# Layer one's linear part spread over 57 pieces of the adjacency matrix, its scaled rows made four pieces sooner, two product triples for every piece

## The chip, the cores and the metric

The kernel runs on one core of a Trainium2 chip. The metric is the device time of one execution in microseconds (us), as the median of several runs. Five engines work side by side and meet at semaphores: TensorE (PE in the rows, its weight loads PEld), VectorE (DVE), ScalarE (ACT), GpSimd (POOL), and SyncE (SP), which here only issues the DMAs.

## What is computed

Four graph layers run one after another on x (4096 x 128, f32) and a symmetric 0/1 matrix adj (4096 x 4096, f32, 67 MB). After each layer the row is added to its input and normalized. Only the first layer is touched by the change:

```
deg  = sum(adj + I, axis=1);  dinv = deg ** -0.5
h    = x @ W.T + b                       # the linear part, 4096 x 128
h    = (h - mean(h, axis=0)) / (std(h, axis=0, ddof=1) + 1e-6)
x    = layernorm(x + dinv[:, None] * ((adj + I) @ (dinv[:, None] * h)))
```

The layers after it (a softmax over neighbours, a distance-weighted sum, a graph convolution with a state-space scan) use x and adj again, and their code is the same in both kernels.

## The kernel before

All of it happens in `front()`. adj is read once, in 128 pieces of 128 rows x 1024 columns (512 KB each, `NPIECES`), four to a band of 128 rows. SyncE issues piece p into one of six slots as soon as the piece six before it has been read by VectorE (`q_rdy`) and ScalarE (`bits_sum`). For every piece p:

- VectorE turns it into bf16 zeros and ones (`binary`, line 659), into one of two buffers.
- ScalarE sums its bits for the degrees (line 580).
- TensorE transposes it, eight 128x128 blocks, into one of two PSUM banks (line 500).
- One engine casts the bank to fp8 into the big buffer `big`, where the whole transposed adj stays: ScalarE for `p % 4 == 1` (line 588), VectorE otherwise (line 730).

All engines run their own list in a fixed order. In VectorE's turn for piece p stand `binary(p + 1)`, then the cast of p (which waits until TensorE has transposed p), then whatever else is tied to p. `binary(p + 2)` waits for the transposes of p, and TensorE's transposes of p wait for the cast of p - 2. So TensorE and VectorE can be about one piece apart and no more.

Other work is tied to pieces by number:

- **Statistics, pieces 0 to 10.** `x_turned(g)` transposes 512 rows of x (line 422), `raw_linear(g)` multiplies them by W (line 433), VectorE's `raw_stats(g)` takes mean and variance (line 663). There are eight groups g of 512 rows.
- **Scaled linear part.** `scaled_weights()` after piece `WS_AT` = 13 turns the scaled weights. Then `linear(g)`, one for each of the pieces 14 to 21, makes h: a product of a row of ones with the bias (line 451, f32, contraction over one row), and four 128-column products with the x block as weights (line 454, f32). `lin_in` copies the result out one piece later, on ScalarE for even g and VectorE for odd g.
- **Scaled rows.** When band group g (16 pieces) is complete, h is scaled by dinv and split into three bf16 parts, z1: `degrees`, `z_mul`, `z_res`, `z_lo` on VectorE (lines 692 to 711) and `z_hi`, `z_mid` on ScalarE (lines 556 and 560), at 18, 20, 22, 24 and 21, 23 pieces past 16g.
- **Product triples.** `entry(g, k, jb)` is one triple: three products of a 128-row part of z1 with 512 columns of adj, summed in the bank of column block k (line 476). Blocks on the diagonal (line 471) have a 128-column product with the identity in each part (line 473), which adds I. 168 triples can start during the load. The table `in_load` gives, for group g, at most two per piece from piece 16g + 26 on, and one in every third piece. 126 fit in; the other 42 and the 88 triples of the last groups run after the last piece, in `after`.

A group's triples wait for its z1 parts and its casts. When all triples of a column block are done, ScalarE, TensorE, VectorE and GpSimd finish layer one for its rows, and layer two begins.

Of the kernel before, what the change touches and what calls it, by code (L numbers as in the profile page):

```python
# [20 lines left out]
CH = 512  # L21
# [41 lines left out]
def build(nc, x, adj, W0, b0, Hv, W2, B2, gcn_w, gcn_b, ln_g, ln_b, w_in, conv_w, conv_b, w_xp,  # L63
          w_dt, b_dt, A_log, D_skip, w_out, out):
    with ExitStack() as ctx:
# [211 lines left out]
        WS_AT = 13  # L277
        adj_t = adj.rearrange("(t p) j -> t p j", p=P)

        ENTRY_FROM = 26  # L280
        DEG_AT, MUL_AT, HI_AT, RES_AT, MID_AT, LO_AT = 18, 20, 21, 22, 23, 24

        def evicts_on_act(p):

            return p % 4 == 1
# [26 lines left out]
        def front():  # L312
            with nc.Block() as block:  # L313
# [102 lines left out]
                def _(pe):  # L416
# [43 lines left out]
                    def entry(g, k, jb):  # L460

                        if g > ready[0]:
# [3 lines left out]
                            pe.wait_ge(at_dve, evicts_dve(16 * g + 15))  # L466
                        for part in range(3):
# [24 lines left out]
                    for p in range(NPIECES):  # L492
# [60 lines left out]
                def _(act):  # L553
# [8 lines left out]
                    def lin_in(g):  # L562
                        if g % 2 == 0:
                            act.wait_ge(lin_ps, g + 1)
                            nc.scalar.copy(lin_at[g], bank[3][:, :]).then_inc(lin_act, 1)
# [8 lines left out]
                    for p in range(NPIECES):  # L574
                        if p < NC and p % 2 == 0:
                            act.wait_ge(p_tp, p + 1)
                            nc.scalar.copy(xT0[:, p * CH:(p + 1) * CH], bank[3][:, :]).then_inc(xT_act, 1)
# [12 lines left out]
                        if WS_AT + 2 <= p < WS_AT + 2 + NC:  # L590
                            lin_in(p - WS_AT - 2)
                        for g in range(NC - 1):
                            if p == 16 * g + HI_AT:
                                z_hi(g)
                            if p == 16 * g + MID_AT:
# [54 lines left out]
                def _(dve):  # L650
# [33 lines left out]
                    def lin_in(g):  # L684
                        if g % 2 == 1:
                            dve.wait_ge(lin_ps, g + 1)
                            nc.vector.tensor_copy(lin_at[g], bank[4][:, :]).then_inc(lin_dve, 1)
# [30 lines left out]
                    for p in range(NPIECES):  # L718
                        if p + 1 < NPIECES:
                            binary(p + 1)  # L720
                        if p < NC and p % 2 == 1:
                            dve.wait_ge(p_tp, p + 1)
# [1411 lines left out]
```

## Time and profile before

| | before |
|---|---|
| median of 3 runs | 1149.91 us (1149.82 to 1151.16) |
| profiled execution: its own time / its span | 1151.3 / 1149.6 us |
| PE busy | 1011.1 us (88%) |
| DVE busy | 823.0 us (72%) |
| ACT busy | 590.8 us (51%) |
| POOL busy | 555.0 us (48%) |
| read of adj: first cast to bf16 to the last triple tied to a piece | 13.2 to 262.8 us of the span |
| remaining triples and the end of layer one's products | 262.8 to 357.2 us |

In the timeline's rows the columns are start and duration in us, engine, line, operation, tile written <- tiles read, and in square brackets the idle time before with what ended it. In a table by windows the columns are the stretch and its length, the busy time of PE, PEld, DVE, ACT and POOL with the number of instructions in brackets, the granted clock, the share of the DMA engines and GB/s. A row counts as busy from start to end of an instruction, and two neighbours can overlap a little; the distance between starts is what an instruction costs when its engine is full. TensorE's granted clock (PEclk) is 1.00 at 2.4 GHz and 0.50 at 1.2 GHz.

### The profile page before, as it was taken

How to read it: one execution, taken by the hardware profiler on the slowest of the kernel's cores; microseconds unless marked ns; L12 is line 12 of the kernel's file. 1: busy time of each engine (PE TensorE's matmuls, PEld its weight loads, DVE VectorE, ACT ScalarE, POOL GpSimd, SP SyncE). 2: the span in 40 equal slices, each digit the busy share in tenths (PEclk: the TensorE clock that was granted, in tenths of full speed). 3: DMA queues.
4: the chain of work that ended last, by engine and by line, in shares of the span. 5: the costliest groups of instructions: out<-in, count | busy, mean ns of one | idle time of the engine just before them, and what ended most of it. 6: DMA issues, size and time to landing. Idle time of an engine off the chain costs nothing.

```text
span 1149.6 us, 14512 instructions
## 1 busy us (share of the span) xinstructions
PE 1011.1 (88%) x4814; PEld 513.8 (45%) x4814; DVE 823.0 (72%) x1408; ACT 590.8 (51%) x1206; POOL 555.0 (48%) x551
## 2 busy tenths in 40 slices
PE   4786789999989999999977899999999999887573
PEld 3454455554445555554433343544444443433231
DVE  4768998992087654443117797898989899898984
ACT  3557777881034111111155657676666767666531
POOL 0000000000021010000019899999999999999993
PEclk9676799999999999999998999999999999998887
DMA  8748888980000000000213344343444344444431
GB/s 279 248 150 291 289 294 290 312 282 1 1 1 10 1 1 1 1 1 1 92 49 100 124 124 157 124 145 118 147 150 139 132 134 142 130 145 132 147 128 47
DMA packets 65680, 145.38 MB, mean 126 GB/s; under 512 B 8889, under 2 KB 13761, under 8 KB 65473
## 3 DMA queue, kind: packets, MB, share of 16 engines
q1 hardware_dynamic: 65600, 144.41, 38.4%
q8 instruction: 39, 0.64, 0.2%
q14 instruction: 41, 0.33, 0.1%
HBM read 139.67 MB, written 4.72 MB: 126 GB/s over the span
## 4 chain that ended last, share of the span: by engine, by line
PE 27%; POOL 11%; issue 8%; DVE 4%; ACT 1%; DVEq 0%; POOLq 0%; ACTq 0%
PE bank L1668 12%; PE bank L906 8%; POOL z L1820 6%; PE bank L1638 3%; POOL z L1828 2%; POOL xs L1820 1%; DVE bank L1867 1%; PE bank L1653 1%; PE bank L1679 1%; PE bank L1644 1%; POOL xs L1828 1%; DVE z L1867 1%; POOL big L1804 1%; DVE z L1874 0%; POOL mst L1794 0%
## 5 line engine op out<-in xcount | busy, mean ns | idle before, releaser
L1668 PE MATMUL bank<-z,ident 128*128 128x512 f32 x368 | 185.6, 638 | 32.6 <-DVE z L1874 25.7
L1820 POOL TENSOR_TENSOR z<-big 128x512 f32<-128x512 f32 x152 | 189.6, 1282 | 0.6 <-PE bank L1668 0.2
L906 PE MATMUL bank<-big,z 128*128 128x512 fp8e4 x768 | 173.3, 379 | 1.0 <-PEq L313 1.0
L525 PE MATMUL bank<-z,big 128*128 128x388 bf16 x1024 | 169.5, 327 | 0.4 <-DVE z L818 0.4
L476 PE MATMUL bank<-big,z 128*128 128x512 fp8e4 x672 | 161.5, 386 | 0.2 <-DVE big L730 0.2
L1778 ACT ACTIVATE bank<-big,alog 128x512 f32<-128x512 f32 x224 | 145.6, 685 | 19.6 <-DVE z L1848 10.7
L580 ACT ACTIVATE z<-z 128x1024 f32<-128x1024 uint32 x128 | 134.7, 1054 | 39.4 <-DVE q_mem L659 39.1
L1867 DVE TENSOR_TENSOR_SCAN bank<-bank,state,z 128x512 f32<-128x512 f32 x94 | 116.5, 1280 | 29.3 <-POOL z L1820 11.7
L730 DVE CAST big<-bank 128x1024 fp8e4<-128x1024 bf16 x96 | 117.1, 1221 | 27.3 <-PE bank L500 26.0
L525 PEld LDWEIGHTS bank<-z,big 128*128 128x128 fp8e4 x1024 | 99.1, 97 | 70.4 <-issue 0.7
L1668 PEld LDWEIGHTS bank<-z,ident 128*128 128x128 f32 x368 | 71.8, 202 | 127.1 <-issue 59.1
L500 PE MATMUL bank<-ident_bf,q_mem 128*128 128x128 bf16 x1024 | 91.1, 242 | 39.7 <-DVE q_mem L659 39.1
L1867 DVE TENSOR_TENSOR_SCAN z<-bank,state,z 128x512 f32<-128x512 f32 x90 | 110.5, 1269 | 13.4 <-issue 5.7
L906 PEld LDWEIGHTS bank<-big,z 128*128 128x128 bf16 x768 | 73.8, 98 | 98.8 <-issue 18.5
L1828 POOL TENSOR_TENSOR z<-z,big 128x512 f32<-128x512 f32 x90 | 112.9, 1282 | 3.5 <-ACT state L1760 3.3
L390 POOL TENSOR_TENSOR dinv<-deg,neg_half 128x4 f32<-128x4 f32 x8 | 10.7, 1343 | 212.9 <-DVE deg L695 212.9
L500 PEld LDWEIGHTS bank<-ident_bf,q_mem 128*128 128x128 bf16 x1024 | 73.9, 109 | 73.1 <-DVE q_mem L659 56.9
L476 PEld LDWEIGHTS bank<-big,z 128*128 128x128 bf16 x672 | 64.1, 100 | 64.7 <-issue 4.4
L1820 POOL TENSOR_TENSOR xs<-big 128x512 f32<-128x512 f32 x72 | 90.1, 1284 | 0.2
L659 DVE TENSOR_SCALAR q_mem<-z 128x1024 bf16<-128x1024 f32 x128 | 85.4, 685 | 3.4 <-PE bank L500 2.5
L1668 PE MATMUL bank<-xs,ident 128*128 128x512 f32 x144 | 73.3, 636 | 11.0 <-DVE xs L1874 10.7
L410 POOL TENSOR_TENSOR st_b<-miss,neg_half 128x4 f32<-128x4 f32 x8 | 8.1, 1015 | 141.0 <-DVE miss L885 141.0
(238 smaller groups left out, 1324.4 us busy)
## 6 DMA issues: line engine op xcount, KB each, us to landing
z<-in_adj_dram SPq DMA_DIRECT2D x128, 512.0 KB, 4.9
big<-bc_rows SPq DMA_DIRECT2D x256, 256.0 KB, 3.5
x_rows<-xs SPq DMA_DIRECT2D x1, 2048.0 KB, 9.0
xs<-x_rows SPq DMA_DIRECT2D x8, 256.0 KB, 3.8
out_dram<-q_mem SPq DMA_DIRECT2D x8, 256.0 KB, 3.2
z<-in_L_gnn_conv_w_dram SPq DMA_DIRECT2D x1, 512.0 KB, 4.4
bc_rows<-big SPq DMA_DIRECT2D x7, 64.0 KB, 3.1
win<-in_L_gnn_w_in_dram SPq DMA_DIRECT2D x1, 256.0 KB, 2.7
```

The costliest lines, as they stand in the source:

```text
L476: last = nc.tensor.matmul(acc(k)[:, :], z, at8[:, 4 * k:4 * k + 4, jb, :], start=(jb == 0 and part == 0), stop=(jb == T - 1 and part == 2))
L500: last = nc.tensor.transpose(bank[p % 2][:, :].bitcast(BF16)[:, b * P:(b + 1) * P], q01[:, p % 2, b * P:(b + 1) * P], ident_bf[:, :])
L525: last = nc.tensor.matmul(row_bank(r)[:, 0:ZW], at8[:, r, jb, :], z2[:, jb, 0:ZW], start=(jb == 0), stop=(jb == T - 1))
L580: nc.scalar.activation(a, a.bitcast(U32), ACT.Copy, scale=2.0 ** -23, accum_out=miss[:, p:p + 1]).then_inc(bits_sum, 1)
L659: nc.vector.tensor_scalar(q01[:, p % 2, :], a, 1.0, None, ALU.is_equal).then_inc(q_rdy, 1)
L730: nc.vector.tensor_copy(big[:, p * PW:(p + 1) * PW], bank[p % 2][:, :].bitcast(BF16), saturate=False)\
L906: last = nc.tensor.matmul(l3_bank(k)[:, :], z1[:, jb, part * D:(part + 1) * D], at8[:, 4 * k:4 * k + 4, jb, :], start=(i == 0), stop=(i == ...
L1668: nc.tensor.matmul(Y[h][:, :], ident[:, :], w_pairs[pair(t)][h], start=first_of_chunk(t), stop=last_of_chunk(t)).then_inc(m["summed"], 1)
L1778: nc.scalar.activation(decay(t, h)[:, :], own(c)["dt"][h], ACT.Exp, scale=Aneg[:, h, n:n + 1])\
L1820: nc.gpsimd.tensor_tensor(w_pairs[pair(t)][h], own(c)["dtu"][h], bs[t % BUFS], ALU.mult)\
L1828: nc.gpsimd.tensor_tensor(w, w, cs_[s % BUFS], ALU.mult).then_inc(m["prod_p"], 1)
L1867: nc.vector.tensor_tensor_scan(w if is_pool(t) else dA, dA, w, state[:, h, n:n + 1], ALU.mult, ALU.add)\
```

## The change

Everything changed lies in how work is tied to pieces:

- `raw_linear(g)` stands at piece 2g + 1 and `x_turned(g)` at piece 2g, so the statistics take 16 pieces rather than 9.
- `scaled_weights()` moves from piece 13 to 20. `linear(g)` stands at piece 21 + 5g (21, 26, 31, 36, 41, 46, 51, 56) rather than 14 + g, and uses banks 5 and 6.
- The scaled rows of group g are made at 16, 17, 18, 19, 19, 20 pieces past 16g (eight later for g = 0).
- The triples of group g start at piece 16g + 22 (30 for g = 0), and every piece takes two. 148 triples fit in the load rather than 126, and 20 rather than 42 are left for the time behind it.
- ScalarE casts for `p % 10 in (1, 4, 7)`: 39 pieces rather than 32.

No instruction is added or removed but for the 7 casts that change engine.

```
-        WS_AT = 13
+        WS_AT, LIN_EVERY = 20, 5
-        ENTRY_FROM = 26
-        DEG_AT, MUL_AT, HI_AT, RES_AT, MID_AT, LO_AT = 18, 20, 21, 22, 23, 24
+        ENTRY_FROM = 22
+        DEG_AT, MUL_AT, HI_AT, RES_AT, MID_AT, LO_AT = 16, 17, 18, 19, 19, 20
+        def piece(g, at):
+            return 16 * g + at + (0 if g else 8)
         def evicts_on_act(p):
-            return p % 4 == 1
+            return p % 10 in (1, 4, 7)
...
-            quota = 2 if p % 3 else 1
-            now = [e for e in queue[:quota] if p >= 16 * e[0] + ENTRY_FROM]
+            quota = 2
+            now = [e for e in queue[:quota] if p >= piece(e[0], ENTRY_FROM)]
...
+                            pe.wait_ge(raw_read, NC)
...
-                        b = bank[3 + g % 2]
+                        b = bank[5 + g % 2]
...
+                            if g == 3:
+                                pe.wait_ge(lin_act, NC // 2)
+                                pe.wait_ge(lin_dve, NC // 2)
...
-                        if p < NC:
-                            x_turned(p)
-                        if 1 <= p < 1 + NC:
-                            raw_linear(p - 1)
+                        if p < 2 * NC:
+                            if p % 2 == 0:
+                                x_turned(p // 2)
+                            else:
+                                raw_linear(p // 2)
                         if p == WS_AT:
                             scaled_weights()
-                        if WS_AT + 1 <= p < WS_AT + 1 + NC:
-                            linear(p - WS_AT - 1)
+                        for g in range(NC):
+                            if p == WS_AT + 1 + LIN_EVERY * g:
+                                linear(g)
```

ScalarE's and VectorE's lists (`lin_in`, `raw_stats`, `spread`, the copies of x) are moved to match.

TensorE at the first linear parts. L438 and L439 are `scaled_weights()`, L500 the transposes of a piece (x8), L451 and L454 one `linear(g)`. Before:

```order
L438 MATMUL bank<-ident,big 128x128
L439 MATMUL bank<-ident,bcol 1x128
L500 MATMUL bank<-ident_bf,q_mem 128x128 x8
L451 MATMUL bank<-big,ones_f 128x512
L454 MATMUL bank<-big 128x128 x4
L500 MATMUL bank<-ident_bf,q_mem 128x128 x8
```

The same place of the changed kernel, where L443 and L444 are `scaled_weights()`, L509 the transposes, L457 and L460 `linear(g)`:

```order
L443 MATMUL bank<-ident,big 128x128
L444 MATMUL bank<-ident,bcol 1x128
L509 MATMUL bank<-ident_bf,q_mem 128x128 x8
L457 MATMUL bank<-big,ones_f 128x512
L460 MATMUL bank<-big 128x128 x4
L509 MATMUL bank<-ident_bf,q_mem 128x128 x40
L457 MATMUL bank<-big,ones_f 128x512
L460 MATMUL bank<-big 128x128 x4
```

Between two linear parts stand the transposes of five pieces now, and of one before.

TensorE where the triples of group 2 begin, with the bank that each row writes (bank2 to bank4 hold the sums). Before, from the last transposes ahead of them:

```order
L500 MATMUL bank0<-ident_bf,q_mem 128x128 x8
L476 MATMUL bank2<-big,z1 128x512 x6
L500 MATMUL bank1<-ident_bf,q_mem 128x128 x8
L476 MATMUL bank2<-big,z1 128x512 x6
L500 MATMUL bank0<-ident_bf,q_mem 128x128 x8
L476 MATMUL bank3<-big,z1 128x512 x3
L500 MATMUL bank1<-ident_bf,q_mem 128x128 x8
```

The same triples in the changed kernel, where L485 is the product's line:

```order
L509 MATMUL bank0<-ident_bf,q_mem 128x128 x8
L485 MATMUL bank2<-big,z1 128x512 x6
L509 MATMUL bank1<-ident_bf,q_mem 128x128 x8
L485 MATMUL bank2<-big,z1 128x512 x6
L509 MATMUL bank0<-ident_bf,q_mem 128x128 x8
L457 MATMUL bank6<-big,ones_f 128x512
L460 MATMUL bank6<-big 128x128 x4
L485 MATMUL bank3<-big,z1 128x512 x6
```

The third piece has two triples rather than one, and the last linear part (piece 56) stands ahead of them.

VectorE behind the first linear part, with what each row waits for. L672 is `binary`, L744 the cast, L694 and L695 copy the turned weights; the changed kernel from piece 20's cast on:

```order
L744 CAST big<-bank 128x1024 [waits q_tp]
L694 COPY big<-bank 128x128 [waits ws_tp]
L695 COPY big<-bank 1x128
L672 TENSOR_SCALAR q_mem<-z 128x1024 [waits q_tp,landed4]
L672 TENSOR_SCALAR q_mem<-z 128x1024 [waits q_tp,landed5]
L744 CAST big<-bank 128x1024 [waits q_tp]
```

Before, the first linear part's place on VectorE (L659 is `binary`, L730 the cast, L687 the copy of a linear part):

```order
L659 TENSOR_SCALAR q_mem<-z 128x1024 [waits q_tp,landed3]
L730 CAST big<-bank 128x1024 [waits q_tp]
L659 TENSOR_SCALAR q_mem<-z 128x1024 [waits q_tp,landed4]
L730 CAST big<-bank 128x1024 [waits q_tp]
L659 TENSOR_SCALAR q_mem<-z 128x1024 [waits q_tp,landed5]
L730 CAST big<-bank 128x1024 [waits q_tp]
L687 COPY big<-bank 128x512 [waits lin_ps]
```

In the changed kernel a piece that ScalarE casts (21) is the one that carries the first linear part, so two `binary` rows follow each other and then comes a cast that waits for the transposes behind the linear part.

## Rows read from the trace of the kernel before

**Rows 1.** Windows from binary 0 to 22, 38, 54, 70, 86; then load's end, `after`

```profile
13.20:73.30 60.10, 50.58 (x295) 33.08 (x296) 43.94 (x67) 33.95 (x57) 2.28 (x2) 0.77 0.71 230
73.30:104.30 31.00, 19.10 (x168) 13.60 (x165) 26.90 (x40) 23.48 (x40) 1.39 (x1) 0.71 0.79 259
104.30:133.20 28.90, 21.01 (x176) 14.16 (x176) 26.16 (x35) 22.59 (x39) 1.39 (x1) 0.74 0.86 285
133.20:161.90 28.70, 24.23 (x199) 15.64 (x200) 25.86 (x35) 22.43 (x39) 1.39 (x1) 0.80 0.87 287
161.90:191.10 29.20, 23.72 (x190) 14.06 (x188) 25.91 (x35) 22.50 (x39) 1.39 (x1) 0.88 0.87 291
191.10:262.80 71.70, 67.81 (x572) 39.50 (x570) 68.52 (x90) 59.35 (x101) 2.78 (x2) 1.00 0.82 281
262.80:357.20 94.40, 90.45 (x454) 42.99 (x454) 32.05 (x152) 17.41 (x39) 12.84 (x30) 1.00 0.00 1
```

**Rows 2.** Waits of VectorE, 13.2 to 262.8 us: total us, times, longest us

```profile
DVE big L730 <- PE bank L500: 26.0, 28, 4.1
```

**Rows 3.** Timeline of VectorE where one piece (53) is cast by ScalarE

```profile
138.55 0.68 DVE L659 TENSOR_SCALAR q_mem<-z 128x1024 bf16<-128x1024 f32 x1
139.15 1.22 DVE L730 CAST big<-bank 128x1024 fp8e4<-128x1024 bf16 x1
140.28 0.68 DVE L711 TENSOR_TENSOR z<-big,z 128x512 bf16<-128x512 f32 x1
140.88 1.29 DVE L659 TENSOR_SCALAR q_mem<-z 128x1024 bf16<-128x1024 f32 x2
142.70 1.23 DVE L730 CAST big<-bank 128x1024 fp8e4<-128x1024 bf16 x1 [0.53 <-PE bank L500]
```

**Rows 4.** Timeline of TensorE, linear parts 2 and 5, with the next one's start

```profile
55.88 2.07 PE L451 MATMUL bank<-big,ones_f 1*128 1x512 f32 x2
57.88 2.08 PE L454 MATMUL bank<-big 128*128 128x128 f32 x8
59.74 1.06 PE L500 MATMUL bank<-ident_bf,q_mem 128*128 128x128 bf16 x8
60.74 2.07 PE L451 MATMUL bank<-big,ones_f 1*128 1x512 f32 x2
...
68.35 1.12 PE L451 MATMUL bank<-big,ones_f 1*128 1x512 f32 x2
69.41 1.16 PE L454 MATMUL bank<-big 128*128 128x128 f32 x8
70.40 0.61 PE L500 MATMUL bank<-ident_bf,q_mem 128*128 128x128 bf16 x8
70.94 1.12 PE L451 MATMUL bank<-big,ones_f 1*128 1x512 f32 x2
```

**Rows 5.** Timeline of TensorE, first triples of group 3, then the full rate

```profile
169.96 1.04 PE L500 MATMUL bank<-ident_bf,q_mem 128*128 128x128 bf16 x8 [1.72 <-DVE q_mem L659]
170.78 2.77 PE L476 MATMUL bank<-big,z 128*128 128x512 fp8e4 x6
173.34 1.06 PE L500 MATMUL bank<-ident_bf,q_mem 128*128 128x128 bf16 x8
...
177.09 0.61 PE L500 MATMUL bank<-ident_bf,q_mem 128*128 128x128 bf16 x8
177.54 1.46 PE L476 MATMUL bank<-big,z 128*128 128x512 fp8e4 x6
178.83 0.61 PE L500 MATMUL bank<-ident_bf,q_mem 128*128 128x128 bf16 x8
```

**Rows 6.** Windows between changes of the granted clock (linear parts; linear parts; transposes alone)

```profile
38.70:66.00 27.30, 23.83 (x101) 15.37 (x101) 13.99 (x26) 12.46 (x22) 0.87 (x1) 0.50 0.57 175
66.00:79.60 13.60, 10.93 (x86) 7.36 (x86) 11.29 (x18) 7.91 (x14) 1.41 (x1) 1.00 0.51 162
130.80:144.50 13.70, 7.86 (x53) 5.53 (x54) 12.64 (x17) 11.02 (x20) 0.00 (x0) 0.50 0.88 299
```

More of the change, by code:

```diff
@@ L564, in lin_in @@
                             act.wait_ge(lin_ps, g + 1)
-                            nc.scalar.copy(lin_at[g], bank[3][:, :]).then_inc(lin_act, 1)
+                            nc.scalar.copy(lin_at[g], bank[5][:, :]).then_inc(lin_act, 1)
                     def norm(k):
@@ L574, in _ @@
                     for p in range(NPIECES):
-                        if p < NC and p % 2 == 0:
-                            act.wait_ge(p_tp, p + 1)
-                            nc.scalar.copy(xT0[:, p * CH:(p + 1) * CH], bank[3][:, :]).then_inc(xT_act, 1)
+                        if p < 2 * NC and p % 4 == 0:
+                            g = p // 2
+                            act.wait_ge(p_tp, g + 1)
+                            nc.scalar.copy(xT0[:, g * CH:(g + 1) * CH], bank[3][:, :]).then_inc(xT_act, 1)
                         a = slots[p % len(slots)]
@@ L589, in _ @@
                                 .then_inc(at_act, 1)
-                        if WS_AT + 2 <= p < WS_AT + 2 + NC:
-                            lin_in(p - WS_AT - 2)
+                        for g in range(NC):
+                            if p == WS_AT + 2 + LIN_EVERY * g:
+                                lin_in(g)
                         for g in range(NC - 1):
-                            if p == 16 * g + HI_AT:
+                            if p == piece(g, HI_AT):
                                 z_hi(g)
-                            if p == 16 * g + MID_AT:
+                            if p == piece(g, MID_AT):
                                 z_mid(g)
@@ L686, in lin_in @@
                             dve.wait_ge(lin_ps, g + 1)
-                            nc.vector.tensor_copy(lin_at[g], bank[4][:, :]).then_inc(lin_dve, 1)
+                            nc.vector.tensor_copy(lin_at[g], bank[6][:, :]).then_inc(lin_dve, 1)
                     def degrees(g):
@@ L720, in _ @@
                             binary(p + 1)
-                        if p < NC and p % 2 == 1:
-                            dve.wait_ge(p_tp, p + 1)
-                            nc.vector.tensor_copy(xT0[:, p * CH:(p + 1) * CH], bank[4][:, :]).then_inc(xT_dve, 1)
+                        if p < 2 * NC and p % 4 == 2:
+                            g = p // 2
+                            dve.wait_ge(p_tp, g + 1)
+                            nc.vector.tensor_copy(xT0[:, g * CH:(g + 1) * CH], bank[4][:, :]).then_inc(xT_dve, 1)
                         if not evicts_on_act(p):
@@ L731, in _ @@
                                 .then_inc(at_dve, 1)
-                        if 2 <= p < 2 + NC:
-                            raw_stats(p - 2)
-                        if p == 2 + NC:
+                        if 2 <= p < 2 + 2 * NC and p % 2 == 0:
+                            raw_stats(p // 2 - 1)
+                        if p == 1 + 2 * NC:
                             spread()
@@ L739, in _ @@
                             weights_in()
-                        if WS_AT + 2 <= p < WS_AT + 2 + NC:
-                            lin_in(p - WS_AT - 2)
+                        for g in range(NC):
+                            if p == WS_AT + 2 + LIN_EVERY * g:
+                                lin_in(g)
                         if p == 34:
@@ L748, in _ @@
                             for at, do in ((DEG_AT, degrees), (MUL_AT, z_mul), (RES_AT, z_res), (LO_AT, z_lo)):
-                                if p == 16 * g + at:
+                                if p == piece(g, at):
                                     do(g)
```

## The prediction

> **What bounds the kernel now.** I read the busy table by windows first, cut where VectorE starts `binary` for pieces 0, 22, 38, 54, 70 and 86. In every stretch of the load VectorE is the fullest engine: 26.2 of 28.9 us, 25.9 of 28.7, 68.5 of 71.7 [rows 1]. The DMAs move 285 to 291 GB/s there at a share of 0.86 to 0.87, so they follow rather than lead. Then the waits of VectorE: all but a few us of its idle time is the cast waiting for TensorE's transposes, 26.0 us in 28 waits, the longest 4.1 [rows 2]. The first stretch holds most of it, 60.1 - 43.9 = 16.2 us idle. The others have 4.1, 2.7, 2.8, 3.3 and 3.2. Behind the load only TensorE counts: 90.5 of 94.4 us busy, VectorE 32 [rows 1]. So the load costs VectorE's work plus the waits that TensorE gives it, and the time behind it costs TensorE's triples.
>
> **Prices.** From VectorE's timeline, start to start [rows 3]: a `binary` 0.60 us, a cast 1.13, a step of the scaled rows 0.60. I price the copies of x and of the linear parts at 0.60 too (same width in elements, an estimate). Where ScalarE casts a piece, VectorE does only the `binary` and then waits 0.53 for the transposes. TensorE [rows 4, 5]: a linear part with a piece's transposes takes 4.86 us at clock 0.50 (55.88 to 60.74) and 2.59 at 1.00 (68.35 to 70.94). A piece with two triples takes 3.38 us at 0.50 (169.96 to 173.34) and 1.74 at 1.00, of which the transposes are 0.45 and each of six products 0.215. A diagonal triple has three 128-column products more, at 0.45 / 8 = 0.056 each 0.17 us.
>
> VectorE cannot get more than a piece ahead. A linear part at half clock therefore costs it 4.86 - 1.13 - 0.60 = 3.1 us of waiting, and 4.86 - 0.60 = 4.3 where ScalarE casts that piece, since VectorE then has less to do meanwhile. The longest wait of 4.1 is of that kind [rows 2]. At full clock it is 0.9 and 2.0.
>
> **The clock.** The granted clock is 0.50 over 38.7 to 66.0, in which five linear parts run, and 1.00 over the rest of them; it is 0.50 over 130.8 to 144.5, where the pieces have transposes and no triples [rows 6]. So pieces without triples are at half clock soon after they begin, and each group's first triples start there [rows 5]. The changed kernel has linear parts alone at pieces 21, 26, 36 and 51, amid transposes: I take half clock. Parts 31 and 46 come one and three pieces behind triples: a value midway. Parts 41 and 56 lie inside runs of triples: full clock.
>
> The Trainium skill, TensorE: Matmul & The Clock Gate, "HAM oscillation — how this bites in real kernels", says that an array which keeps pausing between groups of matmuls is throttled again each time and that every group begins cold. The trace agrees (0.50 before each group's triples), and it speaks against this change, which takes eight linear parts that stand in a row and sets them apart. By a full clock throughout, the sum below would be some 11 us lower; that is a rival.
>
> **Part by part**, against the profiled execution, 1151.3 us (span 1149.6; 1.4 over the median of 1149.9).
>
> *Pieces 0 to 21.* Leaving the stretch on VectorE: three copies of linear parts (1.8), two of group 0's steps (1.2), one cast (1.1). Busy 43.9 - 4.1 = 39.8. The idle 16.2 shrinks to about 3, as no linear part is left in it (1.6 at the start, the rest 0.5 waits). 42.8 against 60.1: **-17.3**. The statistics spread over 16 pieces keep VectorE's work; a pair of pieces gives TensorE about 2.5 us at full clock (an estimate: two pieces' transposes at 0.45, the four of x no more than that, the product with W like line 451's two rows, 1.1) beside some 3.7 of VectorE, so I cost it at nothing; at half clock it would be about 5 us a pair, and up to 5 us in all.
>
> *Pieces 22 to 37.* Busy 26.9 - 1.1 (a cast) + 2.4 (four more steps of the scaled rows, which all come earlier) + 0.6 (a copy) = 28.8. Waits: part 21 (ScalarE casts) 4.2, part 26 3.1, piece 30 with two triples at half clock 3.38 - 1.73 = 1.7, piece 31 with linear part and triples between 3.3 and 6.8, I take 5.0, part 36 with one step of the scaled rows beside it 2.5, ScalarE's other casts 1.5. 46.8 against 31.0: **+15.8**.
>
> *Pieces 38 to 53.* Six pieces with two triples are TensorE's: 3.4 + 2.3 for the first two while the clock rises, 1.74, 2.13 + 1.74 with linear part 41, 2 x 1.74, diagonals 0.7: 15.5. Then ten pieces of VectorE: ten `binary`, seven casts, 3.0 of other steps = 16.9, and waits 1.7 (part 46), 3.6 (part 51, cast by ScalarE, one step beside it), 0.8. 38.5 against 28.9: **+9.6**.
>
> *Pieces 54 to 69.* Ten of TensorE: 3.4 + 2.3 + 2.13 + 8 x 1.74 + 0.7 = 22.4; six of VectorE 11.3. 33.7 against 28.7: **+5.0**. Before, 5/3 triples a piece made TensorE 1.53 us, less than VectorE's 1.6; two make 1.74, more than the 1.4 that VectorE now needs (0.60 + 0.7 x 1.13). The runs of triples are TensorE's from here on, and the casts moved to ScalarE save nothing in them.
>
> *Pieces 70 to 85.* 3.4 + 2.3 + 12 x 1.74 + 0.7 = 27.2 and 2.8 for the last two: 30.0 against 29.2: **+0.8**.
>
> *Pieces 86 to 127.* 42 x 1.74 + 8 x 0.17 = 74.4, 1.0 where group steps bunch on VectorE, 0.9 from `binary` to transposes: 76.3 against 71.7: **+4.6**.
>
> *Behind the load.* 22 triples fewer, 66 x 0.215 = 14.2, and four diagonals 0.7: **-14.9**. This stretch is TensorE's, and z1 of group 7 is needed only some 30 us into it, so it counts in full. What follows is moved as a block.
>
> ScalarE's seven more casts (no more than VectorE's 1.2 us each, an estimate) are hidden: it is busy 59 of 71.7 us, and has 34 of 60 in the first stretch [rows 1]; without that cover they would cost up to 8. Its two steps at the same piece number (19) wait for VectorE between them, a us or so a group; TensorE needs its casts two pieces later. The new waits for `raw_read`, `lin_act` and `lin_dve` are met long before. SyncE's list keeps its order, and a piece is issued by what ScalarE and VectorE have read, so transfers follow them.
>
> Sum: -17.3 + 15.8 + 9.6 + 5.0 + 0.8 + 4.6 - 14.9 = **+3.6**, so 1154.9 profiled and 1153.5 as a median. The unknown costs are the clock at four linear parts (-9 if full), at 31 and 46 (±2.5), in the statistics (0 to +5) and the rise at each run of triples (±1 each).
>
> **Rivals.**
>
> *The clock stays full.* If linear parts five pieces apart keep it at 1.00, the four half-clock parts save 2.27 each and 31 and 46 another 2.3: -11.4, the sum is -7.8, 1142. For it: the clock did rise amid linear parts at 66.0 [rows 6]. Against: with parts 0 to 3 back to back it stayed at 0.50 from 38.7 on, and transposes alone leave it there too. It decides if the linear parts of pieces 21, 26, 36 and 51 take 2.1 rather than 4 us.
>
> *The waits overlap more than I add.* I charge some 45 us of waits to pieces 22 to 85. A tenth of that too much puts the sum at -1: no change, 1149.
>
> *Handshakes and the statistics at half clock.* ScalarE stands in `z_mid` while VectorE casts, its casts come late, TensorE waits for a bank once a group (7 x 0.7), and the first 16 pieces lose 3: +8 more, 1161.
>
> **Chances.** Forecast (slower by 2.3 to 8 us) 0.40; full clock 0.28; overlap 0.17; handshakes 0.15. What this kernel's measurement can tell from no change is about 0.2%, 2.3 us. Faster 0.30 (full clock and a little of overlap), same 0.18, slower 0.52. The likeliest case alone has 1152 to 1159; the range of 1141 to 1164 takes in the other cases but for the tails.
>
> **What would show it.** Piece 22's `binary` near 56 us rather than 73; piece 86's near 205 rather than 191; the last triple tied to a piece near 281; the time behind the load near 79.5 us. Single linear parts with 2.1 us rows for their second half; VectorE's waits for transposes near 50 us in place of 26. The prediction is wrong if the load ends before 275 us, or if the clock is 1.00 at those parts.

## The result, and the profile after

The changed kernel is faster: 1142.2 us as a median of five runs (1141.5 to 1148.0) against 1150.5, ratio 0.9942 with a 95% interval of 0.9917 to 0.9968 (a ratio is worked out from all runs, so it can differ a little from that of the medians). In a second lot of eleven runs it was 1141.6 against 1150.4, ratio 0.9924 (0.9893 to 0.9955). I had forecast 1153.5 and "slower". The time is that of my rival with the full clock, but the four linear parts on which it rests ran at half clock all the same.

The profiled execution is the slowest of the first five, 1148.0 us (span 1145.9); that of the second lot, called the repeat here, is a usual one, 1142.0 us (span 1140.0).

The page's busy line and granted clock of the profiled execution of the changed kernel:

```profile
PE 1014.1 (88%) x4814; PEld 515.3 (45%) x4814; DVE 816.7 (71%) x1401; ACT 596.4 (52%) x1213; POOL 555.0 (48%) x551
...
PEclk9857789999999999999988999999999999898797
```

The same windows as [rows 1], cut at the same pieces, of the changed kernel (stretch and length, busy PE, PEld, DVE, ACT, POOL, clock, DMA share, GB/s):

```profile
13.20:56.50 43.30, 28.17 (x227) 17.80 (x227) 39.61 (x59) 32.60 (x55) 0.87 (x1) 0.94 0.90 309
56.50:98.60 42.10, 34.85 (x182) 22.85 (x182) 28.08 (x45) 24.92 (x42) 2.80 (x2) 0.54 0.60 196
98.60:132.70 34.10, 29.01 (x219) 19.68 (x217) 26.31 (x36) 25.06 (x43) 1.39 (x1) 0.80 0.79 262
132.70:163.40 30.70, 25.94 (x210) 16.25 (x210) 25.54 (x35) 22.66 (x38) 1.39 (x1) 0.89 0.77 248
163.40:192.80 29.40, 27.53 (x224) 16.67 (x224) 25.03 (x34) 21.72 (x37) 1.39 (x1) 0.94 0.87 294
192.80:272.10 79.30, 76.93 (x615) 44.92 (x614) 66.46 (x89) 62.82 (x106) 3.79 (x3) 0.98 0.75 253
272.10:351.90 79.80, 76.06 (x381) 36.23 (x381) 32.30 (x151) 18.12 (x41) 11.83 (x29) 1.00 0.00 1
```

And one row of the repeat, pieces 22 to 37, the only stretch in which the two executions lie more than 2 us apart:

```profile
58.20:94.00 35.80, 28.17 (x181) 19.03 (x181) 27.93 (x46) 24.87 (x42) 2.79 (x2) 0.69 0.70 230
```

Beside the forecast, in us:

| pieces | before | forecast | profiled | repeat |
|---|---|---|---|---|
| 0 to 21 | 60.1 | 42.8 | 43.3 | 44.9 |
| 22 to 37 | 31.0 | 46.8 | 42.1 | 35.8 |
| 38 to 53 | 28.9 | 38.5 | 34.1 | 34.2 |
| 54 to 69 | 28.7 | 33.7 | 30.7 | 29.5 |
| 70 to 85 | 29.2 | 30.0 | 29.4 | 29.5 |
| 86 to 127 | 71.7 | 76.3 | 79.3 | 79.1 |
| behind the load | 94.4 | 79.5 | 79.8 | 79.8 |

The first 22 pieces and the time behind the load came out as summed. The middle did not: between pieces 22 and 69 I had charged 119.0 us, and it took 106.9 and 99.5. VectorE's busy time there is near what I had (28.1 against 28.8 in the first of them); the waits are fewer.

VectorE's and ScalarE's largest waits during the load of the changed kernel, profiled execution (total, times, longest):

```profile
DVE big L744 <- PE bank L509: 33.1, 23, 7.2
...
ACT z L592 <- DVE q_mem L672: 26.4, 33, 4.6
ACT big L600 <- PE bank L509: 20.8, 24, 2.6
```

VectorE waits 33.1 us for transposes, of which one wait of 7.2 is a bit of bad luck (below), against 26.0 before [rows 2]. In the repeat it is 26.9 in 21 waits with 3.8 as the longest. These rows count the waits in front of a cast; those in front of a `binary`, for the same transposes, are 5.4 us in the profiled execution, 4.0 in the repeat and 2.5 before. So the repeat has 30.9 us of both kinds and the kernel before 28.5: about the same, where I had forecast some 50. ScalarE's casts now wait 20.8 us for TensorE, before 10.8: part of the waiting has gone to the engine that has time for it.

### The profile page after: what moved, and what is told of

Same layout as the page of the kernel before. It is cut to its first block, busy times and chain, and to the rows that moved or that the text cites. A ratio compares the mean times of both kernels' runs of the same rounds, so it can differ in the third digit from the quotient of the medians.

```text
span 1145.9 us, 14514 instructions
## 1 busy us (share of the span) xinstructions
PE 1014.1 (88%) x4814; PEld 515.3 (45%) x4814; DVE 816.7 (71%) x1401; ACT 596.4 (52%) x1213; POOL 555.0 (48%) x551
## 4 chain that ended last, share of the span: by engine, by line
PE 27%; issue 9%; POOL 8%; DVE 7%; ACT 1%; DVEq 0%; POOLq 0%; ACTq 0%
PE bank L1683 13%; PE bank L921 8%; POOL z L1835 4%; PE bank L1653 3%; DVE bank L1882 2%; POOL z L1843 1%; DVE z L1882 1%; PE bank L1668 1%; POOL xs L1835 1%; PE bank L1694 1%; PE bank L1659 1%; POOL xs L1843 1%; DVE z L1889 1%; DVE bn L1848 1%; DVE xs L1882 0%
## 5 line engine op out<-in xcount | busy, mean ns | idle before, releaser
L1683 PE MATMUL bank<-z,ident 128*128 128x512 f32 x368 | 189.4, 649 | 35.4 <-DVE z L1889 28.9
L485 PE MATMUL bank<-big,z 128*128 128x512 fp8e4 x672 | 160.2, 386 | 0.0
L744 DVE CAST big<-bank 128x1024 fp8e4<-128x1024 bf16 x89 | 108.7, 1221 | 34.0 <-PE bank L509 33.1
L1683 PEld LDWEIGHTS bank<-z,ident 128*128 128x128 f32 x368 | 72.4, 204 | 130.6 <-issue 58.2
L509 PE MATMUL bank<-ident_bf,q_mem 128*128 128x128 bf16 x1024 | 89.3, 240 | 34.2 <-DVE q_mem L672 29.5
L395 POOL TENSOR_TENSOR dinv<-deg,neg_half 128x4 f32<-128x4 f32 x8 | 10.8, 1345 | 210.2 <-DVE deg L708 210.2
L509 PEld LDWEIGHTS bank<-ident_bf,q_mem 128*128 128x128 bf16 x1024 | 73.5, 108 | 65.4 <-DVE q_mem L672 48.1
L485 PEld LDWEIGHTS bank<-big,z 128*128 128x128 bf16 x672 | 64.2, 100 | 65.4 <-issue 4.1
L672 DVE TENSOR_SCALAR q_mem<-z 128x1024 bf16<-128x1024 f32 x128 | 87.0, 685 | 6.4 <-PE bank L509 5.4
```

The lines of the kernel that those rows point to most:

```text
L485: last = nc.tensor.matmul(acc(k)[:, :], z, at8[:, 4 * k:4 * k + 4, jb, :], start=(jb == 0 and part == 0), stop=(jb == T - 1 and part == 2))
L509: last = nc.tensor.transpose(bank[p % 2][:, :].bitcast(BF16)[:, b * P:(b + 1) * P], q01[:, p % 2, b * P:(b + 1) * P], ident_bf[:, :])
L672: nc.vector.tensor_scalar(q01[:, p % 2, :], a, 1.0, None, ALU.is_equal).then_inc(q_rdy, 1)
L744: nc.vector.tensor_copy(big[:, p * PW:(p + 1) * PW], bank[p % 2][:, :].bitcast(BF16), saturate=False)\
L1683: nc.tensor.matmul(Y[h][:, :], ident[:, :], w_pairs[pair(t)][h], start=first_of_chunk(t), stop=last_of_chunk(t)).then_inc(m["summed"], 1)
```

## The experiments

Each run is an edit of the changed kernel unless it says "the kernel before". Ratios are to the kernel before on the same chip. The runs stand on four chips (medians of the kernel before 1149.6 to 1150.4 us), so a difference of two medians from different chips is good to about 1 us beside their own spread; the comparisons by casts (old casts, 2, 4, 7 and 0, 4, 8, against the changed kernel) are all on one chip.

| run | median us | ratio | 95% interval |
|---|---|---|---|
| changed kernel, repeat | 1141.6 | 0.9924 | 0.9893 to 0.9955 |
| before, new casts only | 1142.4 | 0.9938 | 0.9918 to 0.9958 |
| before, spread only | 1153.4 | 1.0030 | 1.0018 to 1.0043 |
| spread, new casts | 1143.5 | 0.9927 | 0.9896 to 0.9959 |
| spread, tighter steps | 1159.6 | 1.0074 | 1.0049 to 1.0099 |
| changed, old casts | 1157.0 | 1.0052 | 1.0029 to 1.0075 |
| changed, old triples | 1148.7 | 0.9983 | 0.9970 to 0.9997 |
| changed, linear parts in a row | 1140.2 | 0.9927 | 0.9902 to 0.9952 |
| changed, casts at 0, 4, 8 | 1148.3 | 0.9967 | 0.9944 to 0.9989 |
| changed, casts at 2, 4, 7 | 1137.3 | 0.9876 | 0.9840 to 0.9912 |
| changed, quarters | 1139.2 | 0.9905 | 0.9888 to 0.9921 |
| changed, unused products | 1135.6 | 0.9876 | 0.9857 to 0.9896 |
| unused products, casts at 2, 4, 7 | 1133.0 | 0.9844 | 0.9819 to 0.9869 |
| unused products, quarters | 1138.2 | 0.9879 | 0.9838 to 0.9920 |
| unused products, in a row | 1138.8 | 0.9884 | 0.9835 to 0.9933 |

**The changed kernel again.** No edit.

> The changed kernel once more, to have it on the same chip as the kernels beside it. Its five runs ran from 1141.5 to 1148.0 us, with mean granted clocks of 0.950 to 0.939, the slower the lower the clock. If the phase of the clock makes these differences, this lot spreads again by some 5 us and the order by clock is kept. Ratio to the kernel before 0.992 to 0.995.

Measured 1141.6 us, nine runs from 1140.7 to 1144.3 and two at 1148.7 and 1149.3. In the first lot the mean clocks were 0.939 (1148.0), 0.946 (1145.4 and 1142.1), 0.948 (1142.2) and 0.950 (1141.5), and in this lot the two at 1149 have 0.941. So the slowest runs do have less clock. The two profiled executions show where the clock differed. TensorE in the profiled execution around the linear part of piece 31:

```profile
79.78 1.06 PE L509 MATMUL bank<-ident_bf,q_mem 128*128 128x128 bf16 x8
80.77 2.07 PE L457 MATMUL bank<-big,ones_f 1*128 1x512 f32 x2
82.78 2.08 PE L460 MATMUL bank<-big 128*128 128x128 f32 x8
...
87.84 1.37 PE L509 MATMUL bank<-ident_bf,q_mem 128*128 128x128 bf16 x16
```

The same place in the repeat:

```profile
79.50 0.61 PE L509 MATMUL bank<-ident_bf,q_mem 128*128 128x128 bf16 x8
80.04 1.12 PE L457 MATMUL bank<-big,ones_f 1*128 1x512 f32 x2
81.09 1.16 PE L460 MATMUL bank<-big 128*128 128x128 f32 x8
...
83.71 1.06 PE L509 MATMUL bank<-ident_bf,q_mem 128*128 128x128 bf16 x16
```

Between the transposes of pieces 31 and 32 lie a linear part and two diagonal triples: 8.06 us at half clock (79.78 to 87.84) and 4.21 with the linear part at full. VectorE waits 1.79 and 7.16 us around this place in the profiled execution and 2.94 in the repeat: 6.0 us, as much as lies between the two executions.

**Who casts which piece.** Three edits of one line:

```
-            return p % 10 in (1, 4, 7)
+            return p % 4 == 1            # old casts: 32
+            return p % 10 in (2, 4, 7)   # 39 casts, one right behind every linear part
+            return p % 10 in (0, 4, 8)   # 38 casts, none at or right behind one
```

> The changed kernel with only the casts put back (ScalarE casts for p % 4 == 1, 32 pieces). Theory A (a linear part costs VectorE little where ScalarE casts the piece behind it): pieces 26, 36, 46, 56 lose that neighbour (27, 37, 47, 57 are cast by ScalarE only in the changed kernel; here 57 and 37 are, 27 and 47 are not), and VectorE has 7 casts of 1.13 us more: 3 to 6 us slower than the changed kernel, about 1147. Theory B (the casts save nothing, since TensorE has the runs of triples, and the clock did it): within 2 us of the changed kernel.

> The changed kernel with ScalarE's casts at p % 10 in (2, 4, 7): as many casts, but every linear part (21, 26, 31, ...) now has a piece cast by ScalarE right behind it. Theory A: the waits behind linear parts 21, 31, 51 (3.8 us and more in the changed kernel) fall to about 1 us each, 3 to 8 us faster than the changed kernel. Theory B: no difference beyond 2 us, as the number of casts and TensorE's work are the same.

> The changed kernel with ScalarE's casts at p % 10 in (0, 4, 8): 38 casts, and no linear part has a piece cast by ScalarE at it or right behind it. Theory A: every linear part at half clock costs VectorE about 3.1 us of waiting, as I had summed, 3 to 6 us slower than the changed kernel. Theory B: no difference beyond 2 us.

Measured 1157.0, 1137.3 and 1148.3 us against 1141.6: +15.3, -4.3 and +6.7. Number and total work of the casts are nearly the same in the last two, so it is their place. The linear parts' clocks are the same in both profiled executions (21, 26, 36 and 51 at half, the others at full, but 31 rises only in its first row with 0, 4, 8). Theory B falls, and theory A holds in direction, though the old casts cost far more than its 3 to 6 us. The waits of VectorE for transposes tell the two placings apart. With casts at 2, 4, 7:

```profile
DVE big L744 <- PE bank L509: 17.7, 21, 1.3
...
DVE q_mem L672 <- PE bank L509: 9.9, 9, 2.8
```

With casts at 0, 4, 8:

```profile
DVE big L744 <- PE bank L509: 37.6, 32, 3.3
...
DVE q_mem L672 <- PE bank L509: 1.0, 4, 0.3
```

The longest wait of a cast is 1.3 us in the first of them, but part of the waiting is then in front of `binary`. Both kinds together are 27.6 us against 38.6: 11.0 less, and that is the distance between the two times. From binary 22 to binary 38, with four of the parts, it is 33.7 us against 40.7. (ScalarE's waits in `z_mid` differ as well, 6.0 against 13.7 us, so not all of it need be the linear parts.)

With the old casts the price is not the casts' work alone either. The profiled executions are 13.0 us apart. From binary 22 to binary 86 it is 141.3 us against the repeat's 128.9, with the same linear parts at half clock, and from 86 to 127 74.4 against 75.4: all of it lies ahead of piece 86. Seven casts more are 7.9 us, and VectorE's waits for GpSimd's power of the degrees (line 714) are 7.4 us against 2.9.

The mechanism behind a linear part is to be seen in the changed kernel's own trace. VectorE behind the linear parts of piece 21 (cast by ScalarE; piece 22 by VectorE) and piece 26 (cast by VectorE; piece 27 by ScalarE), both at half clock:

```profile
56.60 1.27 DVE L672 TENSOR_SCALAR q_mem<-z 128x1024 bf16<-128x1024 f32 x2
61.69 1.23 DVE L744 CAST big<-bank 128x1024 fp8e4<-128x1024 bf16 x1 [3.82 <-PE bank L509]
...
68.72 1.22 DVE L744 CAST big<-bank 128x1024 fp8e4<-128x1024 bf16 x1
69.86 0.68 DVE L672 TENSOR_SCALAR q_mem<-z 128x1024 bf16<-128x1024 f32 x1
71.47 0.69 DVE L700 COPY big<-bank 128x512 f32<-128x512 f32 x1 [0.94 <-PE bank L460]
72.08 0.68 DVE L719 TENSOR_TENSOR big<-big,z 128x512 f32<-128x512 f32 x1
```

Behind part 21 VectorE has two `binary` rows and then the cast of 22, which needs the transposes behind the linear part: 3.82 us idle. Behind part 26 the next cast is ScalarE's. VectorE casts 26, does `binary`, and what it waits for is only the end of the linear part itself, 0.94 us, which it needs for the copy of it. Then it has a step of the scaled rows to do while TensorE transposes piece 27. The wait has moved to ScalarE.

**The new casts alone.** The kernel before with that one line changed.

```
-            return p % 4 == 1
+            return p % 10 in (1, 4, 7)
```

> The kernel before with only ScalarE's casts changed (p % 10 in (1, 4, 7)). Putting them back in the changed kernel cost 15.3 us (1157.0 against 1141.6). If the casts are worth that by themselves (VectorE's 7 casts at 1.13 us are 8), this is 1137 to 1143. If most of it is how they fall beside the spread linear parts and the tighter steps of the scaled rows, they bring 2 to 5 us here: 1145 to 1149.

Measured 1142.4 us, -7.2, ratio 0.9938: within the first range, at its slow end, and half of the 15.3. It is about as fast as the whole change, whose ratios are 0.9942 and 0.9924. VectorE's largest wait in its load:

```profile
DVE big L730 <- PE bank L500: 25.1, 27, 3.8
```

That is 26.0 in the kernel before [rows 2]: the waits hardly change in sum, and the gain of the medians is about what seven casts take, 7 x 1.13 = 7.9 us. The two profiled executions can't show where it was gained: of the 8.6 us between them from binary 0 to 127, 4.1 lie ahead of binary 22, where only one cast moved but two linear parts ran at half clock instead of four. The medians do not rest on that: among the runs on this chip with a mean clock of 0.941 or 0.942 the kernel before took 1147.8 to 1150.3 us and this one 1140.9 to 1143.0.

**The spread alone, with the casts, and with the tighter steps.** The kernel before with the linear parts and statistics spread, in edits of the changed kernel:

```
-            return p % 10 in (1, 4, 7)
+            return p % 4 == 1
-        DEG_AT, MUL_AT, HI_AT, RES_AT, MID_AT, LO_AT = 16, 17, 18, 19, 19, 20
+        DEG_AT, MUL_AT, HI_AT, RES_AT, MID_AT, LO_AT = 18, 20, 21, 22, 23, 24
-            return 16 * g + at + (0 if g else 8)
+            return 16 * g + at + (0 if g else 4)
-        ENTRY_FROM = 22
+        ENTRY_FROM = 26
-            quota = 2
+            quota = 2 if p % 3 else 1
```

Two more runs add one thing each to it: the new casts, or the changed kernel's steps.

> The kernel before with the linear parts and the statistics spread as in the change (group 0's steps and triples four pieces later, since its linear part is), and nothing else: old casts, old triples, old steps. By the prices of my forecast eight single parts cost VectorE some 7 us more than eight in a row: 1155 to 1159. By what the runs with the changed casts showed (16.3 us of waits around single parts, 10.1 around parts in a row, yet 1.4 us between the times) it is 1149 to 1154.

> The run with only the spread (old triples, old steps; 1153.4 us) with the changed kernel's casts added. If the casts bring their own 7 to 8 us whatever stands beside them, 1145 to 1147. If they bring about 15 wherever the linear parts are spread, 1138 to 1140.

> The run with only the spread (1153.4 us) with the changed kernel's tighter steps of the scaled rows (16, 17, 18, 19, 19, 20 pieces past the group's start) added, casts and triples as before. With the old casts pieces 16g + 1 and 16g + 5 are ScalarE's, just where z_mul waits for GpSimd and where z_mid has waited: if the tighter steps are what makes the old casts so dear in the changed kernel (putting them back cost 15.3 us there, they are worth 7.2 in the kernel before), 1158 to 1162. If not, 1151 to 1155.

Measured 1153.4, 1143.5 and 1159.6. So spreading costs 3.8 us by itself (statistics, linear parts and group 0's later start together; less than my forecast's prices gave), the casts on top of it bring 9.9 (more than the 7.2 of the kernel before, less than 15), and the tighter steps cost 6.2, as the run's first range had it. ScalarE's and VectorE's waits during the load show what the steps do. With the spread only:

```profile
ACT z L571 <- DVE big L719: 1.9, 5, 0.6
...
DVE win L714 <- POOL dinv L395: 1.1, 1, 1.1
```

With the tighter steps as well:

```profile
ACT z L571 <- DVE big L719: 17.0, 6, 5.1
...
DVE big L714 <- POOL dinv L395: 5.4, 6, 0.9
```

Without them line 714 waits only once, for the last group. `z_mid` (line 571) stands in ScalarE's list at the same piece as `z_res` in VectorE's, and waits for it 2.8 us each time on average (longest 5.1), with the next pieces' bit sums and casts behind it. One such place, group 2, on ScalarE:

```profile
130.45 1.06 ACT L592 ACTIVATE z<-z 128x1024 f32<-128x1024 uint32 x1
...
133.91 0.62 ACT L571 CAST z<-big 128x512 bf16<-128x512 f32 x1 [2.31 <-DVE big L719]
```

and on VectorE just before it, where `z_mul` stands at a piece that ScalarE casts and so meets GpSimd's power too early:

```profile
127.53 0.69 DVE L672 TENSOR_SCALAR q_mem<-z 128x1024 bf16<-128x1024 f32 x1
129.12 0.69 DVE L714 TENSOR_TENSOR big<-big,dinv 128x512 f32<-128x512 f32 x1 [0.90 <-POOL dinv L395]
```

With the new casts the steps cost the same, 5.2 us (1143.5 to 1148.7, the run with the old triples), so the casts don't make them dear. ScalarE's wait is 6.6 us there and not 17.0, so its size doesn't set the cost either. VectorE's own wait for GpSimd (5.4 us and 0.9 in one more row) is as large as the cost with the old casts, but with the new ones it is 1.8 of 5.2. Which part of the handshake sets the cost was not tried.

**The triples put back.**

```
-            quota = 2
+            quota = 2 if p % 3 else 1
-        ENTRY_FROM = 22
+        ENTRY_FROM = 26       # group 0 from 30 as in the change
```

> The changed kernel with the triples put back: at most two a piece and one in every third, from 26 pieces past each group's start on (from 30 for group 0), so that 42 stay for behind the load. By my sum: 14.9 us more behind the load, and the load shorter by what TensorE's runs of two triples cost VectorE, 4 to 9 us: 1147 to 1152. If the load does not get shorter, 1156.

Measured 1148.7, in the range: the triples bring 7.1 us net, 14.9 behind the load (by the forecast's sum) less about 8 in it. With the old casts they bring 2.6 (1159.6 to 1157.0).

**Linear parts in a row again.**

```
-        WS_AT, LIN_EVERY = 20, 5
+        WS_AT, LIN_EVERY = 20, 1
```

> The changed kernel with its eight linear parts in a row again, at pieces 21 to 28 (all else as changed, the casts too). In the repeat of the changed kernel VectorE idles 16.3 us around the eight parts; in the kernel before, with them in a row, 18.0. Theory A (what a part costs is set by who casts the piece at it and behind it, so spreading alone brings little): 1140 to 1146 us, within 4 us of the changed kernel (1141.6). Theory C (spreading is where the gain comes from): 6 us or more slower than it.

Measured 1140.2 us: no slower than spread. Theory C falls. (The twelve runs go from 1138.1 to 1151.4, so the 1.4 us below the changed kernel say nothing.)

**Quarters.** Each linear part in four, a piece each:

```
-                    def linear(g):
+                    def linear(g, q):
...
-                        nc.tensor.matmul(b[:, :], ones_f[0:1, :], brow.unsqueeze(1).broadcast_to([1, 4, P]),
-                                         start=True, stop=False)
-                        for q in range(4):
+                        nc.tensor.matmul(b[:, q * P:(q + 1) * P], ones_f[0:1, :], brow, start=True, stop=False)
...
+        LIN_PIECES = [*range(20, 30), *range(32, 38), *range(44, 54), *range(64, 70)]
```

> The changed kernel with each linear part cut in four (one 128-column product of the bias and one of x each), one quarter to a piece, all in pieces without triples (20 to 29, 32 to 37, 44 to 53, 64 to 69). A quarter takes about 1 us at half clock and 0.5 at full, so that TensorE's piece stays at or under VectorE's 1.7. Theory A: the 16.3 us that VectorE idles around the parts fall to some 4, 1128 to 1133 us. A rival: the quarters push every piece just past what VectorE needs where ScalarE casts (0.6 us), and the waits come back in smaller pieces: 1138 to 1142.

Measured 1139.2, the rival's answer. The trace of TensorE, two quarters:

```profile
58.92 0.79 PE L458 MATMUL bank<-big,ones_f 1*128 1x128 f32 x2
59.65 0.80 PE L459 MATMUL bank<-big 128*128 128x128 f32 x2
60.23 1.06 PE L509 MATMUL bank<-ident_bf,q_mem 128*128 128x128 bf16 x8
61.22 0.79 PE L458 MATMUL bank<-big,ones_f 1*128 1x128 f32 x2
```

A piece with a quarter takes TensorE 2.30 us at half clock (58.92 to 61.22), where I had expected it to stay at or under VectorE's 1.7: 0.73 us pass from the bias's first row to the first product of the x block, and 0.58 from there to the transposes. Whole parts make the change from one to the other 8 times, quarters 32 times. That this is what eats the gain was not tried by itself.

**Unused products, to hold the clock.**

```
+                        if 21 <= p < 86 and not in_load[p]:
+                            for _ in range(2):
+                                nc.tensor.matmul(bank[7][:, :], ident_bf[:, :],
+                                                 ident_bf[:, :].unsqueeze(1).broadcast_to([P, 4, P]),
+                                                 start=True, stop=True)
```

> The changed kernel with two more 512-column products of the identity (result unused) in every piece from 21 to 85 that has no triples. It tests the clock's share: they take 0.85 us at half clock, 0.43 at full, and should keep the clock at 1.00 through the linear parts and at the start of each run of triples. If the clock is worth what I summed, the parts at 21, 26, 36, 51 cost 2.3 us less of TensorE's time each and three starts 2 us each, of which half reaches VectorE: 1133 to 1137. If the products fill what slack there was, 1142 or more.

Measured 1135.6 us, -6.1, though TensorE has more to do. The granted clock on its page:

```profile
PEclk9989999999999999999979999999999999898788
```

and the linear part of piece 26; one at half clock takes 3.86 us from its first row to the next transposes [rows 4]:

```profile
68.05 1.12 PE L457 MATMUL bank<-big,ones_f 1*128 1x512 f32 x2
69.10 1.16 PE L460 MATMUL bank<-big 128*128 128x128 f32 x8
70.09 0.59 PE L524 MATMUL bank<-ident_bf 128*128 128x512 bf16 x2
```

Here 2.04 us. Only part 21 was still at half clock. The gain is not where these parts are: from binary 22 to 38 the profiled execution takes 35.4 us and the repeat 35.7. It is 2.6 us from there to 54 (31.7 against 34.3), and 3 us from 70 to 127, where the runs of triples begin at full clock.

**Combinations.** The unused products, here from piece 16 on instead of 21, with the casts at 2, 4, 7; with quarters (one product a piece); and with the linear parts in a row (no products in pieces 21 to 28, which hold them).

> The changed kernel with ScalarE's casts at p % 10 in (2, 4, 7), and two unused 512-column products in every piece from 16 to 85 without triples. Alone these brought 4.3 and 6.1 us. If the waits that they take away are different ones (who is waited for, and how long TensorE takes), they add: 1130 to 1133. If both take the same waits behind the linear parts, 1134 to 1136.

> The changed kernel with its linear parts cut in quarters, one to a piece, and one unused 512-column product in every piece from 16 to 85 without triples. Quarters alone: 1139.2, of which half the quarters ran at half clock. At full clock a quarter and its piece's transposes take TensorE 0.95 us and VectorE waits for neither: 1129 to 1134. If the clock stays down all the same, 1138 to 1141.

> The changed kernel with its linear parts in a row (pieces 21 to 28) and two unused 512-column products in every other piece from 16 to 85 without triples. In a row alone: 1140.2; the unused products brought 6.1 us beside the spread parts. If their gain comes from the linear parts at full clock, they bring less here, where the clock rose after the first part anyway: 1137 to 1140. If it comes as much from the first triples of each run, 1132 to 1136.

Measured 1133.0, 1138.2 and 1138.8. The first is the fastest kernel of the study: ratio 0.9844, 16.5 us under the kernel before, and it computes all that the others do. The gains add for the most part (8.6 us of 4.3 + 6.1). The products bring 1.4 us to the parts in a row and 6.1 to the spread ones, and that is two things at once. Pieces 38 to 85, with three starts of triples, take 82.4 us with them and 88.3 without (parts in a row), so nearly 6 us of the clock's gain lie in the starts. But the first three of the eight parts in a row ran at half clock with the products, and only one without, and pieces 22 to 37 took 43.1 us instead of 38.3. The first rows of its first four parts (line 457), TensorE:

```profile
58.95 2.07 PE L457 MATMUL bank<-big,ones_f 1*128 1x512 f32 x2
63.80 2.07 PE L457 MATMUL bank<-big,ones_f 1*128 1x512 f32 x2
68.67 2.07 PE L457 MATMUL bank<-big,ones_f 1*128 1x512 f32 x2
73.53 1.21 PE L457 MATMUL bank<-big,ones_f 1*128 1x512 f32 x2
```

4.86 us from one to the next. The products ahead of the row did not keep the clock up in it. With the quarters the six runs went from 1124.2 to 1139.3, too wide to say more than that it is no better than with the casts.

## Why the prediction was wrong, point by point

In short: the step that failed is the price of VectorE's waits for TensorE in pieces 22 to 69 ("VectorE cannot get more than a piece ahead", so 3.1 us for each linear part at half clock that VectorE casts, and each run of triples in full), and with it the worth of the moved casts up to piece 85, which the sum had at about nothing. These pieces took 12.1 us less than charged in the profiled execution and 19.5 in the repeat, and the place and number of ScalarE's casts were worth 7 to 15 us.

The signs that I had named beforehand came out so: piece 22's `binary` near 56 us (56.6; 58.2 in the repeat) and 79.5 behind the load (79.8) did; piece 86's near 205 (192.9; 187.2), the last triple of the load near 281 (272.1; 266.3) and 50 us of waits did not, and the load ended before 275.

**The load is VectorE's work plus the waits that TensorE gives it.** Right as a frame for the profiled runs, but the waits for GpSimd, which I had left out, are a part of it too (up to 7.4 us).

**Pieces 0 to 21, the triples behind the load.** -16.8 against a forecast -17.3 (-15.2 in the repeat), and -14.6 against -14.9. Both hold.

**The casts, one half of the step that failed.** I wrote that the runs of triples are TensorE's "from here on", so "the casts moved to ScalarE save nothing in them", and priced a piece that ScalarE casts mostly by what it costs, the 0.53 us wait and 4.3 instead of 3.1 behind a linear part. Over pieces 22 to 85 it came to about nothing. By themselves the casts are worth 7.2 us, nearly all of the measured gain, and in the changed kernel 15.3. I had the term in the sum only as a cast of 1.1 in each of the first two stretches. From piece 86 on, where the triples never stop, the sentence did hold (75.4 us from binary 86 to 127, and 74.4 with the old casts). It was wrong to take pieces 54 to 85 by it (58.9 us against 62.7 with the old casts), and to see no more than their work in pieces 22 to 53 (70.0 against 78.6).

**The price of a single linear part, the other half.** I took 3.1 us for each at half clock that VectorE casts, since "VectorE cannot get more than a piece ahead". It can by one cast where the next piece is ScalarE's. Part 26 cost 0.94 us of waiting where I had 3.1, and part 36 0.5 (repeat; 0.2 and 0.4 at two rows in the profiled execution) where I had 2.5. Parts 21 and 51 cost nearly what I had said (3.8 for 4.2 and 3.1 for 3.6). Pieces 30 and 31, which I had at 6.7 together, cost 2.9 in the repeat and 8.9 with part 31 at half clock, and the 1.5 for ScalarE's other casts did not appear. So of 18.0 us of waits in pieces 22 to 37 there were 7.9 in the repeat and 14.0 in the profiled execution. The runs with casts at 2, 4, 7 and 0, 4, 8 show it: 11.0 us between them, with the same linear parts at the same places. I had the change's parts and its casts each priced alone, and never put the two lists of piece numbers side by side: 21, 26, 31 ... and 1, 4, 7 mod 10 give 27, 37, 47 and 57 behind every second part.

**Spreading is dearer than a row.** With the old casts the sign was right: +3.8 us alone, where by my prices it was some 7. With the new casts, in the changed kernel, parts in a row and spread ones take the same time (1140.2 and 1141.6).

**The clock.** The forecast of where it is low held for pieces 21, 26, 36 and 51 (2.07 us for the first row of such a part, as in [rows 4]) and in the profiled execution for 31 too; 41, 46 and 56 were at full clock. The rival that gave 1142 asked for full clock at the first four, which was not so: right number, wrong mechanism. What the clock is worth, with the unused products' own time in it, was 6.1 us, where I had 11.4.

**Runs of two triples.** I charged TensorE's time for the run in full and VectorE's time for the pieces behind it in full. They overlap: at the end of group 1's run the transposes of two pieces follow each other with nothing between. TensorE in the profiled execution, its last triple's product and what follows:

```profile
114.34 0.22 PE L482 MATMUL bank<-ident_bf,z 128*128 128x128 bf16 x1
114.40 1.07 PE L509 MATMUL bank<-ident_bf,q_mem 128*128 128x128 bf16 x16
```

VectorE had made both pieces ready beforehand, and begins a third `binary` at 115.1. So 38 to 53 and 54 to 69 came out 4.3 and 3.0 to 4.2 us shorter.

**Pieces 86 to 127.** +7.6 against +4.6: this run of triples starts cold as well, which I had charged to the other three and not to this one. Its first piece:

```profile
194.36 1.01 PE L509 MATMUL bank<-ident_bf,q_mem 128*128 128x128 bf16 x8 [1.47 <-ACT big L600]
195.17 2.73 PE L485 MATMUL bank<-big,z 128*128 128x512 fp8e4 x6
197.73 0.61 PE L509 MATMUL bank<-ident_bf,q_mem 128*128 128x128 bf16 x8
```

3.37 us rather than 1.74, and 1.5 us before it in which TensorE waits for a cast of ScalarE, piece 84's, which stood behind `z_mid`. That is the mechanism of the case that I had called handshakes, at one place.

**Handshakes.** I gave the tighter steps "a us or so a group" of ScalarE's time and nothing in the sum. They cost 5.2 to 6.2 us.

So two terms near zero in my sum were large, of opposite sign (casts -9.9 on top of the spread, steps +5 to +6), and pieces 22 to 69 were charged 12 to 20 us too dear. The two ways of counting overlap and are not to be added, since the casts act on just these waits.

What stays open: why the old casts cost 15.3 us in the changed kernel but 9.9 beside the spread alone. The tighter steps are not it (10.9 with them and the old triples). The rest, 4.4, shows up only together with the new triples. Open too is the size of the linear parts' share in it against that of the waits for GpSimd: no run moved the steps of the scaled rows away from ScalarE's casts and left all else.

## What to carry to other kernels

Where two in-order engines may be only one item apart, the cost of a long job on one is set by what the other has to do around that very item: put the lists of item numbers side by side, and place the long job where the partner's next step belongs to a third engine. A change of who does a cheap step can be worth more than the rearrangement that it comes with, so price it alone, and with the rest. When the tensor engine is throttled between bursts and its jobs delay others, some unused products in the gaps can pay, but measure each placing.

## What the runs showed of the hardware that I had not expected

Two unused 512-column bf16 products a piece kept the granted clock at 1.00 for nearly all of pieces 26 to 85, with data that is an identity, mostly zeros, and took 6.1 us off the kernel. They do not keep it up in all company: with f32 linear parts in a row behind them (and no products among these) the first three ran at 0.50, and one product a piece beside the quarters left it at 0.50 until 86 us, ten quarters long. Whether the third linear part, piece 31's, was at full or half clock differed between executions of the same kernel, and this one coincidence (8.06 us or 4.21 between two pieces' transposes) is where the 6 us lie between the two profiles of the changed kernel.
